# Expert stage: gate and up of unit n+2 issued ahead of down of unit n on TensorE

**Profiler page.** How to read it: one execution, slowest core, us unless ns; L and a number is a source line. 1 busy time by engine, 2 the same in 40 slices (tenths; PEclk the granted TensorE clock), 3 DMA queues, 4 the chain that set the end, 5 groups by cost and what they waited for, 6 DMA issues and landing times. The chain is left out here.

```text
span 6581.2 us, 108583 instructions
## 1 busy us (share of the span) xinstructions
PE 5999.4 (91%) x31326; PEld 4233.5 (64%) x31326; DVE 3380.5 (51%) x6637; ACT 2617.2 (40%) x4210; POOL 1655.6 (25%) x1436
## 2 busy tenths in 40 slices
PE   5446999999999999999999966799999999999999
PEld 3343555555555555555555555688888888888888
DVE  3333555555555555555555557555555555555555
ACT  1112444444444444444444411244444444444444
POOL 0002222222222222222222212222222222222222
PEclk7777999999999999999999967799999999999999
DMA  4556777777777777777777743333333333333333
GB/s 112 170 173 213 243 240 242 239 240 239 239 240 239 240 241 238 239 238 239 239 239 241 240 139 113 130 106 120 108 122 106 122 122 106 122 106 120 108 117 112
DMA packets 787841, 1185.51 MB, mean 180 GB/s; under 512 B 46352, under 2 KB 629297, under 8 KB 787692
## 3 DMA queue, kind: packets, MB, share of 16 engines
q1 hardware_dynamic: 513084, 912.41, 44.5%
q10 hardware_dynamic: 274736, 272.86, 12.5%
HBM read 808.88 MB, written 376.25 MB: 180 GB/s over the span
## 5 line engine op out<-in xcount | busy, mean ns | idle before, releaser
L720 ACT ACTIVATE at_probs<-at_scores,at_negmax 128x512 f32<-128x512 f32 x1030 | 743.5, 722 | 1757.0 <-DVE at_negmax L783 1754.9
L783 DVE CUSTOM_DVE_ANT_0 at_scores<-at_bS,at_CS 128x512 f32<-128x512 f32 x1030 | 708.6, 688 | 1297.8 <-PE at_bS L839 1284.4
L875 PE MATMUL at_bX<-at_probsT,at_val 128*32 128x512 f32 (+1 forms) x2048 | 1062.1, 600 | 58.7 <-ACT at_probsT L728 55.0
L839 PE MATMUL at_bS<-at_ident,at_PS 128*128 128x128 f32 x6692 | 1022.1, 291 | 0.0
L839 PEld LDWEIGHTS at_bS<-at_ident,at_PS 128*128 128x128 f32 x6692 | 825.7, 191 | 251.3 <-issue 251.3
L1338 POOL TENSOR_TENSOR ex_wlo<-ex_raw,ex_whi 128x768 fp32r<-128x768 f32 x266 | 492.6, 1853 | 1676.7 <-ACT ex_whi L1365 1676.7
L1381 ACT ACTIVATE ex_hidhi<-ex_hid 128x512 fp32r<-128x512 f32 x528 | 334.0, 633 | 1080.6 <-DVE ex_hid L1402 1060.4
L1396 DVE SCALAR_TENSOR_TENSOR ex_gated<-ex_pu,ex_raw,ex_silu 128x512 f32<-128x512 f32 x528 | 396.6, 751 | 702.8 <-ACT ex_silu L1377 491.9
L834 PEld LDWEIGHTS at_bS<-at_st 64*128 64x128 f32 x1030 | 188.5, 183 | 872.0 <-issue 638.0
L685 POOL TENSOR_TENSOR at_CS<-at_CS,at_tri_val 128x384 f32<-128x384 f32 x259 | 258.5, 998 | 1847.4 <-DMA at_CS<-scrC 1847.3
L1442 PE MATMUL ex_po<-ex_whi,ex_hidhi 128*128 128x256 f32 x2112 | 607.6, 288 | 17.7 <-DVE ex_hidlo L1405 16.4
(11 more groups left out here) (169 smaller groups left out, 8954.5 us busy)
## 6 DMA issues: line engine op xcount, KB each, us to landing
at_CS<-scrC SPq DMA_DIRECT2D x259, 768.0 KB, 4.5
at_PS<-scrP SPq DMA_DIRECT2D x259, 768.0 KB, 6.6
ex_share<-wT SPq DMA_DIRECT2D x267, 512.0 KB, 4.2
scrC<-at_genC ACTq DMA_DIRECT2D x260, 512.0 KB, 3.0
scrP<-at_genP ACTq DMA_DIRECT2D x260, 512.0 KB, 4.1
ex_raw<-in_wexp SPq DMA_DIRECT2D x267, 385.0 KB, 3.1
at_st<-stack SPq DMA_DIRECT2D x260, 192.0 KB, 5.3
at_tab<-tabs SPq DMA_DIRECT2D x260, 128.0 KB, 6.2
```

The lines of the kernel that those rows point to most:

```text
L720: nc.scalar.activation(probs[t % 2][:, :], scores[t % 2][:, :], ACT.Exp, bias=negmax[:, qb:qb + 1], scale=-1.0).then_inc(exped, 1)
L783: nc.vector.tensor_tensor_reduce(out=scores[t % 2][:, :], in0=b_S[t % 2][:, :], in1=CS[n % HPT][:, col(qb, 0):col(qb, T)], scale=-SCALE, s ...
L839: mm = nc.tensor.matmul(b_S[t % 2][:, kb * P:(kb + 1) * P], PS[n % HPT][:, c:c + P], ident[:, :], start=False, stop=True, skip_group_check ...
L875: nc.tensor.matmul(b_X[n // 2][r:r + rows, :], val[n // 2][:, kb, DKS * (n % 2):DKS * (n % 2) + rows], probsT[n % 2][:, kb, :], start=kb = ...
```

**Timings so far.**

- time, median of 3 runs: 6593.64 us (6589.91 to 6604.42)
- span of the profiled execution: 6581.2 us
- TensorE matmul busy: 5999.4 us, 91%
- TensorE weight load busy: 4233.5 us, 64%
- VectorE busy: 3380.5 us, 51%
- ScalarE busy: 2617.2 us, 40%
- GpSimd busy: 1655.6 us, 25%

**Task.**

```python
aff = jax.nn.sigmoid(x @ Wr + br)                 # x: (tokens, 256), 32 experts
top_v, top_i = jax.lax.top_k(aff, 8)
w_full = ...                                      # normalised top-8 weights, zero elsewhere
shared = (silu(x @ Wg_s + bg_s) * (x @ Wu_s + bu_s)) @ Wd_s + bd_s
gate = silu(einsum('th,ehi->eti', x, Wg) + bg[:, None, :])
up = einsum('th,ehi->eti', x, Wu) + bu[:, None, :]
down = einsum('eti,eih->eth', gate * up, Wd) + bd[:, None, :]
return shared + einsum('te,eth->th', w_full, down)
```

**Patch.** TensorE's program in a turn issues gate and up of unit n+2 before down of unit n. Waits, buffers and all other engines' programs stay as they are.

```diff
                     for u in range(UNITS):
                         j, h = u // 2, u % 2
                         n = blk * (2 * EA) + turn * UNITS + u
-                        down(n, j, h)
                         gate_up(n + 2, (j + 1) % EPT, h,
                                 blk if u < UNITS - 2 else (blk * TURNS + turn + 1) // TURNS)
+                        down(n, j, h)
```

**Forecast.** TensorE was taken to bound the expert stage inside a block, at 4.23 us a unit. Boundaries +30, the end +3 and turns inside blocks -22 gave +11 us, so 6604 us, range 6581 to 6626.

**Outcome.** About level: a run takes 0.26% more time than it did.

| | before | after |
|---|---|---|
| time, median of 6 runs | 6596.27 us (6589.57 to 6604.42) | 6613.36 us (6603.35 to 6617.63) |
| ratio, 95% interval | | 1.0026 (1.0014 to 1.0037) |
| profiled execution: time, span | no time listed, 6581.2 us | 6613.88 us, 6612.1 us |
| TensorE matmul busy | 5999.4 us | 6011.3 us |

The kernel became slower by 17.1 us in the medians.

The account below looks back on a forecast made before the run.

Parts of the forecast that it names:

- GpSimd's chain from the block's last down sets that moment, the stall grows by 4.23 us, at seven boundaries 30 us: At each block's start, TensorE's wait before the fifth unit's gate and up grows by 4.23 us, 30 us over seven boundaries.
- At the very end 2.8 us more: At the kernel's very end, gate and up no longer runs behind the last down, which costs 2.8 us more.
- About 22 us back inside the blocks: Inside blocks, down comes 8.5 us instead of 4.23 after its gate and up, giving about 22 us back over 88 turns.
- The loop's branch may add: Inside a block, the loop's branch, now covered by short down matmuls, may add time; no size or chance given.

**Why the prediction was right, and where it was not.**

The main cause of the measured outcome: at each of seven block boundaries TensorE can't start gate and up of the new block's fifth unit before GpSimd has added the residual, waited for the hidden state, split it and split the weights. That moment lies 22.0 to 22.8 us after the block's last down in either order. The new order puts gate and up of the next block's second unit ahead of that last down, where it no longer fills the wait, and down of the third unit behind the wait. So each block takes 4.26 us longer (294.77 to 299.03 us), 29.8 us in seven. With the load of the hidden state issued 10 us earlier, ahead of the output's stores, the wait for it went, the blocks of the two orders took the same (295.86 and 295.78 us) and the new order was 6.9 us slower. With the delays inside a block removed instead, by rounding the weights after an expert's second half, the new order was 36 us slower (6591.07 against 6554.55 us, on two chips on which the kernel before took the same) and a block 4.95 us longer.

- The forecast of 6604 us, range 6581 to 6626, with slower the likeliest: 6613.36 us, 17.1 us above before where 11 were forecast. Right in direction and near in size.
- "GpSimd's chain from the block's last down sets that moment, the stall grows by 4.23 us, at seven boundaries 30 us": confirmed, at 29.8 us. The idle itself grew by only 3.2 us a boundary in the mean (4.6 to 7.8 us, 0.9 of the latter before the bias matmuls). The other 1.0 us went to slower matmuls ahead of the wait.
- "At the very end 2.8 us more": the traces show 1.0 us in all outside the seven blocks. The first block took 1.9 us more, and the expert stage had begun 0.9 us earlier.
- "About 22 us back inside the blocks": the reasoning behind this term failed, and its size is open. It was that down of n waits for a chain behind its gate and up, and that a longer distance covers more of it. Between the two traces it gave nothing back. From the seventh down of a block to its last TensorE took 253.7 us in both, where the same work without a wait takes 249.8. The chain isn't of fixed length. ScalarE rounds an expert's weights, for which it waits for their load, ahead of the silu of the second half, and the load waits for VectorE's product of the second half before. That loop took 8.61 us in the mean before and 8.65 after, against 8.47 us of TensorE work. It delays the chain until the distance is used up: the low part of the product, the last thing down waits for, was ready 3.3 to 3.7 us behind its gate and up before, 6.8 to 7.8 us after. With the rounding moved out of the loop it was ready 3.0 to 3.3 us behind in either order, behind a block's first turn no down waited, and TensorE lost 0.0 us a turn. The old order then took 6554.55 us against 6625.04, 1.1% less.
- "The loop's branch may add": nothing of it was seen. With the loop over the load gone, the new order's turns lost 0.0 us.

What stays open is how much the new order gives back inside the blocks in an ordinary execution. Its cost is 17.1 us by the medians of the result, 30.9 us between the traces, and 36 us between the two kernels without the loop. If the boundary costs the same in all three, the medians leave 14 to 19 us given back, not far from the 22 forecast, and the traces leave none. The trace of before is a quick execution, 13 us below its median, and may have waited less inside its blocks than others do. No run shows that. The kernel with the old order in the first and last turn of each block doesn't tell either: it took 9 us more than before, but it lost 4.8 us in a block's last two turns, where the chain, late by then, was needed early again. Without the term of 22 us the forecast would have been 6627 us, 13 us above what was measured; with it, it was 9 us below. The boundary was forecast for the right reason; that the sum came so near is in part luck.

**What to carry to other kernels.**

Ask of a wait whether what it waits for has a fixed length or a pace. Distance between producer and consumer covers a fixed latency. A loop of waits that was slower than the engine (here product, load, rounding, silu, product) used up twice the distance as well, and it was mended by taking one step out of the loop. And look at what a prefetch fills: work that stood in a wait which another engine ends is free, and an order that moves it ahead of or behind the wait pays for it at every boundary.

**What the runs showed of the hardware that was not expected.**

TensorE came out of the boundary at a low clock. Busy time by stretch in the kernel after (stretch, us, busy and count of each engine, granted clock, DMA share, GB/s), in the idle stretch, right behind it, and later:

```profile
4525.20:4532.60 7.40, 0.00 (x0) 0.00 (x0) 0.62 (x1) 1.42 (x2) 7.23 (x4) 0.76 0.51 201
4532.80:4538.40 5.60, 5.60 (x24) 4.70 (x25) 3.85 (x4) 1.32 (x2) 1.51 (x1) 0.72 0.42 131
4560.00:4565.00 5.00, 5.00 (x29) 4.33 (x28) 2.79 (x4) 2.50 (x4) 1.85 (x1) 1.00 0.12 23
```

The granted clock averaged 0.72 in the 5.6 us behind the idle and 1.00 later; the mean mixes the level of 1.2 GHz with that of 2.4. The fifth unit's gate and up took 4.4 to 5.5 us after and 4.5 to 5.3 before, from the first matmul's start to the last one's end, where it takes 3.0 at full speed. The Trainium skill, page "TensorE: Matmul & The Clock Gate", section "What's actually happening", says that the throttled state is the default and activity releases it; these rows agree. Between the kernels before and after, the fifth unit took 4.9 and 5.0 us in the mean, so the longer idle made it hardly worse; between the two kernels with late rounding it took 4.6 and 5.3 us.

A VectorE subtraction of two operands in SBUF did not end until a GpSimd one beside it had. In the kernel with the early load and the old order:

```profile
5109.21 4.81 POOL L1335 TENSOR_TENSOR ex_hlo<-ex_hraw,ex_hhi 128x2048 f32 x1 [0.17 <-POOL ex_hhi L1333]
5110.37 4.21 DVE L1407 TENSOR_TENSOR ex_hidlo<-ex_hid,ex_hidhi 128x512 fp32r<-128x512 f32 x1 [0.78 <-ACT ex_hidhi L1383]
...
5114.72 0.36 PE L1444 MATMUL ex_po<-ex_whi,ex_hidhi 128*128 128x256 f32 x1 [2.11 <-DVE ex_hidlo L1407]
```

It takes 0.69 us elsewhere and took 4.21 us here. It ended 0.56 us after GpSimd's, and TensorE stood 2.11 us for it. The Trainium skill, page "SBUF — State Buffer", section "Who interferes with whom", states that a VectorE instruction with two SBUF inputs contends with a GpSimd instruction that reads SBUF; these rows agree. The kernel before had this at one boundary of seven (4.18 us at 5408.10, TensorE stood 2.93 us), this one at five, where TensorE stood 12.9 us in all. It is one reason why the earlier load brought less than the stall it removed.
